# A transformer layer: reciprocals over 128 partitions, banks emptied by two operations, a reordered first stage, first products fetched ahead of the end

### Which function is being tuned?

```python
x = x + attn(layernorm(x))        # x: (4, 4096, 1024) float32
x = x + ffn(layernorm(x))

def attn(x):                      # 16 heads of 64
    q, k, v = split(x @ Wqkv + bqkv)
    q, k = rope(q), rope(k)       # pairs (x0, x1): x0*cos - x1*sin, x0*sin + x1*cos
    w = softmax(q @ k.T / 8)
    h = x + (w @ v) @ Wo + bo
    return layernorm(h) * gamma + beta

def ffn(x):                       # 1024 -> 4096 -> 1024
    return gelu(x @ w1 + b1) @ w2 + b2
```

### What was edited?

- The block's denominators go by DMA from one row of 1024 to 128 partitions by 8, VectorE takes the reciprocal there, and the result is stored and spread as before; the pieces of a block's end have other lags.
- From the second group on, a rotation first adds its biases in two operations that empty both banks, then multiplies and combines in six more from SBUF.
- In the first stage the statistics of a chunk (M) come one quarter earlier, and the step on ScalarE that makes the deviations (R 0) comes after the transposes of its quarter; x has 12 tiles in flight for 8; some weight loads come later.
- The first four stored products are loaded by events inside the schedule, the first two four steps before the last step of attention, the others after the last F store.
- The last stage's weights alternate among four buffers for two, and the last four transposed tiles are copied by VectorE, no longer by ScalarE.

```diff
@@ -69,7 +69,7 @@
     at_o, left, last_o, o, f = {}, 48, -9, 0, 0
     for c in range(1 + NBASE - ENDS[0], NSTEP // 8):
         first = 8 * c - 5
-        if o < 12 and first >= done[o // 4] + 36 and c >= last_o + 2:
+        if o < 12 and first >= done[o // 4] + 38 and c >= last_o + 2:
             cycles[c] = len(items)
             items.append(("O", None, o))
             at_o[o], last_o, o = c, c, o + 1
@@ -134,9 +134,9 @@
         halves = [(i, y) for i in own for y in range(2)]
         for j in range(4):
             if c + 2 < 8:
-                ev += [("M", 4 * (c + 2) + u, 0) for u in ((0, 1), (2,), (3,), ())[j]]
-                if j == 2:
-                    ev += [("R", c + 2, 0), ("R", c + 2, 1)]
+                ev += [("M", 4 * (c + 2) + u, 0) for u in ((0, 1), (2, 3), (), ())[j]]
+                if j == 3:
+                    ev.append(("R", c + 2, 1))
             part = halves[len(halves) * j // 4:len(halves) * (j + 1) // 4]
             for n, (i, y) in enumerate(part):
                 if n == 1 and 0 <= c + 1 < 8:
@@ -151,6 +151,8 @@
             if len(part) < 2 and 0 <= c + 1 < 8:
                 ev.append(("T", 4 * (c + 1) + j, 0))
             ev += [("D", it, 0) for it, at in moved if at == 4 * c + j]
+            if j == 2 and c + 2 < 8:
+                ev.append(("R", c + 2, 0))
         if 0 <= c + 1 < 8:
             ev.append(("W", c + 1, 0))
         if c == 6:
@@ -179,6 +181,8 @@
         f = ITEMS[i][2]
         then.setdefault(NSTEP + 8 + 4 * x, []).extend([("I", i, 9), ("WL", f + 2, 0)])
         then.setdefault(NSTEP + 12 + 4 * x, []).append(("FS", f, 0))
+    then.setdefault(NSTEP - 4, []).append(("PL", 0, 0))
+    then.setdefault(NSTEP + 40, []).append(("PL", 2, 0))
     for n in range(NSTEP + 48):
         c, t = divmod(n + 5, 8)
         j, kc = divmod(n, KC)
@@ -207,7 +211,7 @@
             ev.append(("PV", n, half))
             if half == 1 and steps[-1] % KC == KC - 1:
                 ev.append(("B", steps[-1] // KC, 0))
-        for piece, lag in ((1, 8), (2, 12), (3, 19), (4, 21)):
+        for piece, lag in ((1, 8), (2, 11), (3, 12), (4, 15), (5, 22), (6, 24)):
             if n - lag >= KC and (n - lag) % KC == 0 and (n - lag) // KC <= len(BLOCKS):
                 ev.append(("B", (n - lag) // KC - 1, piece))
         if t == 7:
...
@@ -354,6 +358,8 @@
         nc.sbuf_tensor("sq_s", [128, 2 * 512], BF16, side="left") as sq_s,
         nc.sbuf_tensor("qao", [128, 2 * 1024], BF16, side="left") as qao,
         nc.sbuf_tensor("pvcb", [128, 1024], F32, side="left") as pvcb,
+        nc.sbuf_tensor("den8", [128, 8], F32, side="left") as den8,
+        nc.sbuf_tensor("rec8", [128, 8], F32, side="left") as rec8,
         nc.sbuf_tensor("recb", [128, 1024], F32, side="left") as recb,
         nc.psum_tensor("ps", [128, 4096], F32) as ps,
         nc.Block() as blk,
@@ -361,11 +367,14 @@
 
 
         x_r = k_fm[:, 2 * S:6 * S].bitcast(F32)
+        x_v = v_tm[:, 5 * KC * 130:5 * KC * 130 + 8192].bitcast(F32)
         tr_b = ps[:, 2560:3072].bitcast(BF16)
         identf = rope_t[:, 0:128]
 
         def x_tile(t):
-            return x_r[:, (t % 8) * DM:(t % 8) * DM + DM]
+            if t % 12 < 8:
+                return x_r[:, (t % 12) * DM:(t % 12) * DM + DM]
+            return x_v[:, (t % 12 - 8) * DM:(t % 12 - 8) * DM + DM]
 
         def ln_tile(t):
             return ring[:, (t % 2) * DM:(t % 2) * DM + DM]
@@ -420,6 +429,11 @@
                 return k_fm[:, k * S + hc * 512:k * S + hc * 512 + 512]
             return v_tm[:, k * KC * 130 + (hc - 8) * 512:k * KC * 130 + (hc - 8) * 512 + 512]
 
+        def w1_at(f):
+            if f < 48 or f % 4 < 2:
+                return wbuf[:, (f % 2) * 2048:(f % 2) * 2048 + 2048]
+            return csn[:, (f % 2) * 1024:(f % 2) * 1024 + 1024].bitcast(BF16)
+
         pre_x = k_fm[:, 4096:8192].bitcast(F32)
         pre_t = [pre_x[:, 0:1024], pre_x[:, 1024:2048], csn[:, 0:1024], csn[:, 1024:2048]]
         y_t = [pvcb, recb]
@@ -465,9 +479,9 @@
 
         def load_w1(engine, f):
             engine.dma_start(
-                wbuf[:, (f % 2) * 2048:(f % 2) * 2048 + 2048],
+                w1_at(f),
                 w1b_s[:, (f % 16) * 2048:(f % 16) * 2048 + 2048],
-            ).then_inc(sb.h("wl%d" % (f % 2 + (f >= 48) * 2)), 16)
+            ).then_inc(sb.h("wl%d" % (f % 2)), 16)
 
         @blk.gpsimd
         def _(gpsimd):
@@ -602,7 +616,7 @@
                 what, ld, arg = ITEMS[i]
                 if i >= NBASE:
                     continue
-                if i == LOAD_END[1]:
+                if i == LOAD_END[5]:
                     load_wkq(1)
                 if i == LOAD_END[ld] and 8 <= ld + 2 < len(LOADS):
                     gpsimd.wait_ge(sb.h("item"), i + 1)
@@ -610,10 +624,11 @@
                         for par in range(2):
                             gpsimd.wait_ge(sb.h("lo%d" % par), 16 * 4)
                     load_tokens(ld + 2)
-                if i == LOAD_END[5]:
+                if i == LOAD_END[8]:
+                    load_wkq(2)
+                if i == LOAD_END[10]:
                     load_wv(1)
-                if i == LOAD_END[7]:
-                    load_wkq(2)
+                if i == LOAD_END[12]:
                     load_wkq(3)
 
             gpsimd.wait_ge(sb.h("item"), REST)
@@ -650,7 +665,7 @@
         def _(sync):
             def load_x(t):
                 sync.dma_start(x_tile(t), x_d[t * 128:(t + 1) * 128, :],
-                               ).then_inc(sb.h("xt%d" % (t % 8)), 16)
+                               ).then_inc(sb.h("xt%d" % (t % 12)), 16)
 
             def load_angles(ld):
                 c = LOADS[ld][2]
@@ -663,6 +678,10 @@
                 sync.wait_ge(sb.h("xs"), u + 1)
                 sync.dma_start(x1_s[:, u * DM:(u + 1) * DM], x_t[turn(u)[0]],
                                ).then_inc(sb.h("st%d" % turn(u)[0]), 16)
+
+            def load_product(g):
+                sync.dma_start(pre_t[g % 4], pre_s[:, g * 1024:(g + 1) * 1024],
+                               ).then_inc(sb.h("pl%d" % (g % 4)), 16)
 
             for t in range(4):
                 load_x(t)
@@ -672,11 +691,13 @@
             for t in range(4, 8):
                 load_x(t)
             load_angles(0)
+            for t in range(8, 12):
+                load_x(t)
             load_angles(1)
             for kind, i, k in SCHED:
-                if kind == "T" and i + 8 < NT:
+                if kind == "T" and i + 12 < NT:
                     sync.wait_ge(sb.h("nrm"), i + 1)
-                    load_x(i + 8)
+                    load_x(i + 12)
                 if kind == "W":
                     sync.wait_ge(sb.h("lnt"), 4 * (i + 1))
                     sync.dma_start(
@@ -714,17 +735,23 @@
                         qs_r[:, p, qi * 512:(qi + 1) * 512],
                     ).then_inc(sb.h("qd%d" % (i % 2)), 16)
 
+
                 if kind == "B" and k == 1:
+                    sync.wait_ge(sb.h("pvf"), i + 1)
+                    sync.dma_start(den8[:, :], pvc[64:65, :]).then_inc(sb.h("d8"), 16)
+                if kind == "B" and k == 3:
                     sync.wait_ge(sb.h("r8"), i + 1)
-                    sync.dma_start(rec_s[i:i + 1, :], pvc[64:65, :]).then_inc(sb.h("rd"), 16)
-                if kind == "B" and k == 2:
+                    sync.dma_start(
+                        rec_s[i, :].rearrange("(p u) -> p u", u=8), rec8[:, :],
+                    ).then_inc(sb.h("rd"), 16)
+                if kind == "B" and k == 4:
                     sync.wait_ge(sb.h("rd"), 16 * (i + 1))
                     if i >= 1:
                         sync.wait_ge(sb.h("ao"), i)
                     sync.dma_start(
                         recb[0:64, :], rec_s[i, :].partition_broadcast(64),
                     ).then_inc(sb.h("rb"), 16)
-                if kind == "B" and k == 4:
+                if kind == "B" and k == 6:
                     p, qi = BLOCKS[i]
                     sync.wait_ge(sb.h("ao"), i + 1)
                     for hh in range(2):
@@ -732,6 +759,14 @@
                             attns_r[64 * hh:64 * hh + 64, p, qi * 512:(qi + 1) * 512],
                             ao_t[:, hh * 512:hh * 512 + 512],
                         ).then_inc(sb.h("as"), 16)
+                if kind == "PL":
+
+
+                    sync.wait_ge(sb.h("item"), F_ITEM[31] + 1)
+                    for par in range(2):
+                        sync.wait_ge(sb.h("ps%d" % par), 16 * (24 if i == 2 else 16))
+                    load_product(i)
+                    load_product(i + 1)
                 if kind == "X1":
                     store_sum(i)
                 if kind == "FS":
@@ -742,7 +777,7 @@
                     ).then_inc(sb.h("ps%d" % (i % 2)), 16)
 
 
-            for g in range(48):
+            for g in range(4, 48):
                 if g == 12:
                     load_attn(sync, 12)
                     load_attn(sync, 13)
@@ -752,25 +787,18 @@
```

(85 more changed lines are left out.)

### What did one profiled run look like?

How to read it: one execution, slowest core, us unless ns; L and a number is a source line. 1 busy time by engine, 2 the same in 40 slices (tenths; PEclk the granted TensorE clock), 3 DMA queues, 4 the chain that set the end, 5 groups by cost and what they waited for, 6 DMA issues and landing times.

```text
span 1887.9 us, 35431 instructions; the slowest of 8 cores (1856.0 to 1887.9 us)
## 1 busy us (share of the span) xinstructions
PE 1631.2 (86%) x11844; PEld 788.5 (42%) x11844; DVE 815.5 (43%) x837; ACT 1274.1 (67%) x1292; POOL 425.0 (23%) x402
## 2 busy tenths in 40 slices
PE   2777899799999999788879978999889958999898
PEld 1333344344444444333334544555445423444343
DVE  3665356554554566331663465343663331510000
ACT  2334477689999888899878967999779804450120
POOL 0443333311211233201310330002311321022101
PEclk9888788899999999999989989999899989999999
DMA  9586876744456356741122433446445457592321
GB/s 248 151 199 162 166 149 145 174 82 83 96 111 128 107 136 160 92 130 39 58 63 90 138 112 101 124 126 207 158 125 181 143 190 238 190 325 92 123 78 67
DMA packets 117222, 258.90 MB, mean 137 GB/s; under 512 B 19104, under 2 KB 62240, under 8 KB 111808
## 3 DMA queue, kind: packets, MB, share of 16 engines
q0 software_dynamic: 48128, 116.40, 26.6%
q1 hardware_dynamic: 68928, 140.25, 24.2%
HBM read 214.52 MB, written 77.73 MB: 155 GB/s over the span
## 4 chain that ended last, share of the span: by engine, by line
PE 55%; DVE 14%; DMA 10%; issue 10%; ACT 9%; SPq 1%; DVEq 0%; ACTq 0%; POOLq 0%; POOL 0%
PE ps L877 17%; PE ps L944 16%; PE ps L917 8%; ACT ring L1095 6%; PE ps L970 6%; DVE pvcb L1317 5%; PE ps L867 4%; DMA k_fm<-pre_s 2%; DMA wbuf<-w1b_s 2%; DMA csn<-pre_s 2%; PE ps L1014 2%; DVE pvcb L1315 2%; DMA k_fm<-x 1%; DMA lnT<-ln_s 1%; PE ps L861 1%
## 5 line engine op out<-in xcount | busy, mean ns | idle before, releaser
L1095 ACT ACTIVATE ring<-ps,negB_t 128x1024 bf16<-128x1024 f32 x1024 | 1101.2, 1116 | 188.4 <-PE ps L917 171.8
L944 PE MATMUL ps<-ring,v_tm 64*65 64x512 bf16 x4096 | 637.5, 387 | 3.8 <-DVE pvcb L1315 2.6
L917 PE MATMUL ps<-qao,k_fm 64*128 64x512 bf16 x2048 | 421.1, 388 | 53.5 <-ACT ring L1095 52.7
L944 PEld LDWEIGHTS ps<-ring,v_tm 64*65 64x65 bf16 x4096 | 246.9, 109 | 235.1 <-issue 105.7
L877 PE MATMUL ps<-k_fm,wbuf 64*128 64x512 bf16 x1312 | 193.3, 387 | 38.4 <-DVE k_fm L1204 35.3
L1317 DVE RECIPROCAL pvcb<-pvcb 1x1024 f32<-1x1024 f32 x32 | 209.4, 6544 | 3.6 <-DVE pvcb L1315 0.5
L917 PEld LDWEIGHTS ps<-qao,k_fm 64*128 64x128 bf16 x2048 | 125.3, 96 | 190.8 <-issue 120.8
L1242 DVE COPY csn<-ps 128x1024 f32<-128x1024 f32 x48 | 58.7, 1224 | 224.9 <-PE ps L877 202.9
L1331 DVE TENSOR_TENSOR pvcb<-ps,pvcb 128x1024 f32<-128x1024 f32 x8 | 9.8, 1224 | 264.7 <-PE ps L970 264.7
L877 PEld LDWEIGHTS ps<-k_fm,wbuf 64*128 64x128 bf16 x1312 | 76.3, 95 | 110.4 <-issue 77.7
L591 POOL TENSOR_TENSOR sq_t<-stg 128x512 bf16<-128x512 bf16 x48 | 51.2, 1067 | 301.1 <-DVE stg L1276 299.0
(11 more groups left out here) (153 smaller groups left out, 1750.8 us busy)
## 6 DMA issues: line engine op xcount, KB each, us to landing
lnT<-ln_s POOLq DMA_DIRECT2D x24, 1024.0 KB, 7.1
wbuf<-w1b_s POOLq DMA_DIRECT2D x48, 512.0 KB, 4.7
pre_s<-csn SPq DMA_DIRECT2D x48, 512.0 KB, 5.2
k_fm<-x SPq DMA_DIRECT2D x32, 512.0 KB, 7.3
k_fm<-pre_s SPq DMA_DIRECT2D x24, 512.0 KB, 6.2
csn<-pre_s SPq DMA_DIRECT2D x24, 512.0 KB, 6.6
csn<-csk SPq DMA_DIRECT2D x32, 256.0 KB, 3.9
csn<-snk SPq DMA_DIRECT2D x32, 256.0 KB, 5.9
```

The source lines that it names most:

```text
L917: last = tensor.matmul(ps[:, b:b + 512], k_fm[half, p * S + kc * 128:p * S + kc * 128 + 128], q_t[half, (j % 2) * 512:(j % 2) * 512 + 512] ...
L944: last = tensor.matmul(pv_b[hh][0:65, :], v_tm[half, v0:v0 + 65], ring[half, r0:r0 + 512], start=(kc == 0 and k == 0), stop=(kc == KC - 1 ...
L1095: scalar.activation(ring[:, (n % RING) * 1024:(n % RING) * 1024 + 1024], ps[:, b:b + 1024], AF.Exp, bias=negB_t[:, p:p + 1], scale=0.125). ...
```

### How long did it take before?

| what | value |
|---|---|
| time, median of 3 runs | 1877.7 us |
| the profiled execution's own time | 1889.79 us |
| its span on the slowest core | 1887.9 us |
| cores, shortest and longest span | 1856.0 to 1887.9 us |
| TensorE matmul busy | 1631.2 us (86%) |
| ScalarE busy | 1274.1 us (67%) |
| VectorE busy | 815.5 us (43%) |
| TensorE busy in the first 207 us | 139.0 us |
| TensorE busy, 800 to 1500 us | 614.75 us |
| ScalarE busy, 800 to 1500 us | 613.31 us |
| reciprocals on VectorE, 32 of 6544 ns | 209.4 us |

### What did the forecast say?

The prediction took the kernel as bound by TensorE and ScalarE handing work to each other; gains of 25 + 28 + 8 + 10 + 6 + 4 = 81 us, less 10 for clock and waits, gave 1807 us, range 1778 to 1838.

### What happened to the run time?

The kernel now needs 5.5% less time.

The changed kernel takes 1777.2 us (median of 4 runs, 1771.27 to 2005.41) where the kernel before, run beside it, takes 1878.1 us. The ratio is 0.9453, 95% interval 0.9414 to 0.9492, so 5.5% faster. In the highest times given here the cores of one die ran at a lower granted clock; the ratios leave such executions out.

A forecast was written before the change was run, and what follows sets the result against it.

The forecast's parts named there:

- the clock: Whole kernel: a denser TensorE may be granted less clock and freed time partly become waits on ScalarE, 10 us back.
- the halving of the first stage's wait: First stage: VectorE and x loads limit next, so only half of TensorE's 47.5 us wait for transposes' copies was counted.
- 25 us for the first stage: First stage: earlier moments and a later ScalarE step remove most of the stall on transposes' copies, gaining about 25 us.
- 10 for the end: End: two products loaded early hide about 6 us of the first gelu wait; four weight buffers return 4 us.
- 46 for attention: Attention: 28 us from the copy behind the reciprocal, 8 us of exp held back, 10 us from the rotations.
- The prediction's strongest rival: First stage limited by transfers gains nothing, half of attention's gain becomes exp waits; 35 us remain, 1843 us; 0.08 within 2%.
- 10 for the rotations: Attention: rotations cost TensorE 17.9 us; shorter reciprocals and banks emptied after two operations return 10 us.
- The 28: Attention: spreading the reciprocal over 128 partitions returns 28 us of TensorE's 35.3 us wait for the copy behind it.
- The 8 us: Attention: perhaps 8 us of exp that ScalarE holds back for moments stuck behind reciprocals come back.
- The early products: End: two products loaded early hide about 6 us of TensorE's 15.1 us wait for the first gelu.
- The four weight buffers: End: four weight buffers return 4 of 6.6 us of TensorE's waits.

### Why the prediction named the right places and came out too small

The main cause of the measured 5.5% is the order of events in the first stage. With that order alone put back, the first exp came at 208.9 us where the changed kernel has it at 162.3: 46.6 us. The second cause is the reciprocal over 128 partitions: put back alone, with the old lags of a block's pieces, it made the attention 37.6 us longer. The prediction named both, forecast 1807 us with a range of 1778 to 1838, and the kernel took 1777.2 us: right in direction and in the places, 30 us too careful in the sum, and just outside the range.

Two steps failed: the clock had the wrong sign, and the halving of the first stage's wait made its term too small. Between the two profiled executions the mean core gained 112 us. 80 of them are idle time of TensorE (32.8 in the first stage, 26.3 in attention, 20.7 at the end), and the prediction's terms, all of them waits, add up to 81. That they agree is partly luck: it took 25 us for the first stage and 10 for the end, which is too little, and 46 for attention, which is too much. The other 32 us are busy time of the same matmuls at a higher granted clock (15.0, 13.0 and 4.0 us), where the prediction took 10 us off. Some of this second part may belong to the profiled execution before, 12 us above its kernel's median, with cores 6 and 7 at 0.944 and 0.941 where the others had 0.951 to 0.963.

**The clock, predicted as 10 us lost with freed time that turns into waits: the wrong sign.** I argued that a denser TensorE may be granted less clock. In the first stage the opposite held: the mean granted clock rose from 0.88 to 0.99 on core 7, and the same 721 matmuls kept TensorE busy 123.2 us for 142.3; on the mean core it was 122.1 for 137.1. The reason stands in the timeline before: behind a wait of 5.30 us eight matmuls take 3.62 us (1.2 GHz), six microseconds later 1.89 us (2.4 GHz). Each such stall was paid twice, once as idle time and once in the slow matmuls behind it, and the prediction priced only the first. The Trainium skill, TensorE: Matmul & The Clock Gate, section "What's actually happening", says that the throttled state is the default and that activity releases it; the two durations agree. With the old order alone put back the clock of the stage was 0.90 again and TensorE 14.0 us longer busy. Over the whole execution the cores' mean clock was 0.941 to 0.963 before and 0.970 to 0.979 after. Nor did freed time turn into waits for exp in sum: TensorE's were 45.8 to 61.7 us over the cores after and 50.6 to 54.1 before.

**First stage, predicted 25 us, measured 48: the mis-sized term.** The mechanism was right. ScalarE's step for a chunk's deviations stood ahead of transposes that it could serve, and waited 62.9 us for moments; this fell to 24.5 us. The step that failed is "VectorE and the x loads come next as limits, so I count half of the 47.5". VectorE does come next: between 60 and 150 us it is busy 78.0 of 90 us, and the chain of work that ended last runs mostly through its operations (core 0). But that limit lies at 13.2 us a chunk, where the old pace was 24.2, and there TensorE is nearly full too: busy 87.9 to 89.1 of the 90 us on the eight cores, at a granted clock of 1.00. So a pace near the best that TensorE's own work allows was open, and the prediction had no number for either limit. Most of TensorE's idle time that is left, 32 to 36 of some 40 us, lies ahead of 60 us. The halving cost 8 us of idle time (25 for 32.8), the clock the other 15. The two halves of the order: ScalarE's step back in its place costs 29.6 us, the moments back as well another 17.0. The transfers were not the limit: 8 tiles in flight for 12 cost 3 to 6 us, and the stage moved 239 GB/s where it had moved 188. The prediction's strongest rival, a stage bound by transfers that gains nothing while half of attention's gain turns into waits, fell with this; it was said to leave 35 us, and its own terms give 33 (half of 46, and 10 at the end), or 23 with the 10 us for the clock.

**Attention, predicted 28 + 8 us for the reciprocal and 10 for the rotations, measured 40.1 in all.** The reciprocal's 36 us came as 37.6 when it was put back alone. The 28 were right in kind: TensorE's wait for the copy behind it was 35.3 us again instead of 9.4. The 8 us, exps that ScalarE holds back for moments, are not shown. ScalarE's 11.1 us of waits for moments in attention did go, but TensorE's waits for exp did not shrink in sum, and of the reciprocal's gain 7 us are busy time of TensorE at a higher clock, which the prediction had not counted; so that the sum fits is partly luck. The Trainium skill, VectorE: DVE Perf Modes, section "Why `tensor_reduce` can't reduce along partition axis", calls each of the 128 partition lanes an independent pipeline; 1x1024 in 6.54 us against 128x8 in 0.20 us agrees. The rotations' 10 us did not come: put back, the attention took 1239.3 us for 1238.6. I counted the banks that come free earlier and not that a rotation grows from six VectorE operations to eight. With the old rotations TensorE waited 14.0 to 28.8 us for them over the cores and 3.4 us for the copy of a block's sums; with the new ones 8.5 to 16.3 and 14.2. The reciprocal's gain is net of a new wait that I did not see coming: VectorE now stands for two transfers in a row, once for 15.67 and 22.04 us, and with it a bound that the exps need. TensorE's longest wait for exp was 16.9 to 23.0 us on four of the eight cores and 6.6 to 10.6 on the others; with the one-row reciprocal it was 6.2 us on all.

**End, predicted 6 + 4 us, measured 24.4.** The copies of the last four transposed tiles were not in my sum at all, although TensorE's 7.2 us wait for ScalarE's copy stood in the trace: put back on ScalarE, the end grew by 8.2 us. The early products, which I priced at 6 us, are worth 2.0, since the third product's load still waits for the last store. The four weight buffers I priced at 4 us; the row of 6.6 us of waits is gone, but they were not tried alone. The rest was read from traces alone: on the mean core TensorE is busy 4.0 us less in that stretch (328.2 to 324.2), at a clock of 0.97 for 0.95. Why 2.9 us of waits for a copy of F are gone stays open.

### What carries over to other kernels?

Where one in-order engine serves two chains, look for the step that waits at its head while work that is ready stands behind it: moving one short operation of ScalarE to the end of its quarter, behind that quarter's scaling and copy, gave 30 us here, more than any buffer. Price a removed stall of TensorE as the idle time and also the matmuls behind it at the low clock (33 and 15 us in the first stage). For the next limit take each engine's busy time in that stage, TensorE's own at full clock included, not a half by feel. A reshaping that makes an operation short but puts a transfer ahead of it should have something else to do on that engine meanwhile; otherwise the engine waits, and what stands behind it too.

### What did the runs show of the hardware that was not expected?

- A denser TensorE was granted more clock, not less: 0.99 for 0.88 in the first stage, with 123.2 of 163.6 us busy for 142.3 of 214.1 (core 7).
- The denominators' transfer, 4 KB from one partition to 128, took 1.9 us at best, 4.8 in the median, and 17.4 at worst from issue to landing, and VectorE waited 57.6 us for it in all (core 0):

```profile
  DMA den<-pvcb: 57.6, 14
...
DMA to landing us min/median/max: 1.9/4.8/17.4
```
